# DLRM tower on one core: the gathers of a tile also wait for the pair products of the tile before in their buffer

## The diff under test

In `gather_tile`, a second wait follows the one on the turned rows. `unit_done` counts gram units of all tiles, two a tile; for tile t of block b the wait is for all units up to those of tile t of block b - 1. For block 0 its value is zero or less for the first tile and the second, and the helper `wait` emits nothing there. Inside the loops it is counted with the loop's register.

```diff
@@ -305,6 +305,8 @@
             def gather_tile(b, late, t):
                 pool.wait_ge(idx_in[t], 16 * (b + 1))
                 wait(pool, group_done, GROUPS * (b - 1) + ROWS_END[t])
+
+                wait(pool, unit_done, UNITS * (TB * (b - 1) + t + 1))
                 pool.sem_inc(tile_open, 1)
                 for k, group in enumerate(ROWS[late]):
                     for j in group:
```

## The computation

```python
e = jnp.stack([tbl_0[ids[:, 0]], ..., tbl_25[ids[:, 25]]], axis=1)
all_emb = jnp.concatenate([bottom_output[:, None, :], e], axis=1)   # 2048 x 27 x 128
gram = jnp.einsum('bfd,bgd->bfg', all_emb, all_emb)
z = gram[:, _TRIU_I, _TRIU_J]                                       # 351 pairs
h = jnp.concatenate([z, r_bottom_output], axis=1)
h = jnp.maximum(h @ W_top1 + b_top1, 0.0)
h = jnp.maximum(h @ W_top2 + b_top2, 0.0)
y = h @ W_top3
```

## Where the time went without the edit

| what | value |
|---|---|
| time, median of 3 runs | 445.62 us (445.32 to 447.46) |
| profiled execution | 445.15 us, span 443.3 us |
| TensorE matmul busy | 333.8 us (75%) |
| GpSimd busy | 321.8 us (73%) |
| VectorE busy | 151.8 us (34%) |
| ScalarE busy | 149.7 us (34%) |
| indirect gathers | 294, 319.0 us busy, mean 1085 ns |
| chain that ended last | GpSimd 58%, issue 19%, DMA 12%, TensorE 7% |
| gathers' transposes (line 344) waiting for a gather's DMA | 70.9 us |

### Profiler output for the unedited kernel

The page is one execution under the profiler, slowest core; times in us unless marked ns, Lnnn a source line. Parts: engine busy times, 40 slices in busy tenths (PEclk is TensorE's granted clock), DMA queues, the critical chain, the costliest instruction groups (busy, mean ns, idle before and its releaser), DMA issues.

```text
span 443.3 us, 13664 instructions
## 1 busy us (share of the span) xinstructions
PE 333.8 (75%) x5850; PEld 293.1 (66%) x5850; DVE 151.8 (34%) x307; ACT 149.7 (34%) x248; POOL 321.8 (73%) x302
## 2 busy tenths in 40 slices
PE   0656567697968959699587977699396976988677
PEld 0556457596768848698387865698286864876466
DVE  4355237507260432508052251507033170421010
ACT  1223443232522252334332342334232432343412
POOL 5778738777777787778777787778777787777520
PEclk9968899799997998799896998989798995999989
DMA  6545834631273213621264212831145212533220
GB/s 168 147 142 144 249 107 130 199 75 43 62 266 76 54 34 123 216 74 30 60 224 121 55 30 63 280 79 40 47 153 189 71 36 62 172 85 115 63 72 9
DMA packets 40205, 48.36 MB, mean 109 GB/s; under 512 B 21428, under 2 KB 31898, under 8 KB 39280
## 3 DMA queue, kind: packets, MB, share of 16 engines
q1 hardware_dynamic: 30640, 28.59, 20.3%
q0 software_dynamic: 9536, 19.35, 16.7%
HBM read 37.41 MB, written 10.49 MB: 108 GB/s over the span
## 4 chain that ended last, share of the span: by engine, by line
POOL 58%; issue 19%; DMA 12%; PE 7%; ACT 2%; DVE 1%; SPq 1%; POOLq 0%
POOL rows L313 58%; DMA raw<-tbl 9%; PE turn_ps L358 3%; DMA rows<-tbl,idx 2%; PE mlp_ps L401 1%; DVE parts L577 1%; PE mlp_ps L412 1%; ACT parts L519 1%; PE gram_ps L372 1%; PE turn_ps L344 1%; PE mlp_ps L387 0%; DMA idx<-idx_rows 0%; ACT feat L474 0%; SPq L272 0%; PE mlp_ps L418 0%
## 5 line engine op out<-in xcount | busy, mean ns | idle before, releaser
L313 POOL DMA_INDIRECT rows<-tbl,idx x294 | 319.0, 1085 | 98.7 <-issue 88.4
L358 PE MATMUL turn_ps<-onehot,parts 125*128 125x256 f32 x976 | 139.5, 306 | 17.9 <-DVE parts L577 17.9
L358 PEld LDWEIGHTS turn_ps<-onehot,parts 125*128 125x128 f32 x976 | 132.7, 214 | 20.3 <-DVE parts L577 10.8
L463 ACT ACTIVATE feat<-turn_ps 128x512 f32<-128x512 f32 (+2 forms) x96 | 83.2, 912 | 92.4 <-PE turn_ps L344 92.4
L559 DVE TENSOR_SCALAR onehot<-ids,const 125x512 fp32r<-125x512 f16 (+1 forms) x256 | 102.5, 474 | 25.7 <-PE turn_ps L358 24.6
L344 PE MATMUL turn_ps<-const,rows 128*128 128x128 f32 x310 | 54.0, 300 | 71.5 <-DMA rows<-tbl,idx 70.9
L570 DVE COPY gram<-gram_ps 128x432 f32<-128x432 f32 x32 | 29.4, 924 | 220.3 <-PE gram_ps L372 220.3
L344 PEld LDWEIGHTS turn_ps<-const,rows 128*128 128x128 f32 x310 | 37.9, 151 | 81.1 <-issue 68.4
L372 PE MATMUL gram_ps<-feat 128*32 128x27 f32 x4096 | 56.6, 198 | 14.5 <-issue 8.3
L372 PEld LDWEIGHTS gram_ps<-feat 128*32 128x32 f32 x4096 | 48.2, 112 | 28.3 <-issue 24.7
L474 ACT ACTIVATE feat<-turn_ps 128x256 f32<-128x256 f32 (+1 forms) x64 | 33.1, 620 | 86.9 <-PE turn_ps L358 86.9
(11 more groups left out here) (16 smaller groups left out, 41.2 us busy)
## 6 DMA issues: line engine op xcount, KB each, us to landing
ids<-idx_cols SPq DMA_DIRECT2D x7, 1024.0 KB
scratch<-gram SPq DMA_DIRECT2D x7, 864.0 KB, 4.0
rows<-tbl,idx POOLq DMA_INDIRECT x294, 2.5
raw<-tbl SPq DMA_DIRECT2D x8, 500.0 KB
scratch<-gram SPq DMA_DIRECT2D x7, 416.0 KB, 5.3
pairs<-scratch SPq DMA_DIRECT2D x84, 29.2 KB
rows<-bottom SPq DMA_DIRECT2D x16, 64.0 KB
scratch_last<-gram SPq DMA_DIRECT2D x2, 432.0 KB, 2.9
```

The costliest lines, as they stand in the source:

```text
L313: pool.indirect_dma_start(rows[t][:, j, :], None, tables[TABLE_AT[j - 1]], bass.IndirectOffsetOnAxis(ap=idx[t][:, j - 1:j], axis=0)).then_ ...
L358: last = pe.matmul(turn_ps[:, n % RING, 2 * a:2 * a + 2, :], parts[:, x, m, c, :], onehot[g % HOT][:, c, a * NB:(a + 1) * NB], start=(c == ...
L463: act.activation(feat[t][:, :, :, group.start:group.stop].rearrange("d q s f -> d f s q"), turn_ps[:, n % RING, 0:len(group), :].rearrange ...
```

## Timing with the edit

The kernel now needs 0.65% more time.

The changed kernel takes 449.98 us (median of 42 runs, 445.52 to 453.60), and the kernel before, in 42 runs with the three shown above among them, 447.78 us (442.35 to 452.20). The ratio is 1.0065, with a 95% interval of 1.0045 to 1.0086: slower by 0.65%. The medians differ by 2.20 us (0.5%); the ratio leaves each kernel's slowest runs out and the medians do not, and since this kernel's runs spread over 10 us both are given. The profiled execution of the changed kernel took 452.23 us (span 450.4), more than its median, so only what differs at the place of the change is read from it directly.

What follows compares the result with a forecast made beforehand. The prediction took GpSimd's chain of 294 gathers to set the pace; a start 2.5 to 3.0 us later, counted as 2.6, added to 445.6 gave 448.2 us, range 446.8 to 449.5.

Steps and rivals of the forecast that it cites:

- Which wait bites, and why only once: Added wait binds only at tile 0 of block 1: unit ends 63.31, gather started 61.09 us; next block 10 us spare.
- The size of the delay: At block 1's first gather: 2.2 us until the unit's end plus 0.3 to 0.8 us to the gather, 2.5 to 3.0 us.
- The sum's 2.6 us: Delay of GpSimd's start at block 1, claimed to reach the kernel's end whole and added as 2.6 us.
- The base of the sum: The time of the kernel before, taken as 445.6 us, to which the delay was added.
- VectorE's part: VectorE's work beside block 1's first gathers stays in place in time, so nothing of the delay is given back.
- the work of other engines does not move the end: Between block 1's pause and the last gather, only GpSimd delays move the end, by the same amount.
- the gathers which VectorE stretches stay stretched: At the start of block 1, gathers VectorE lengthened, one to 4.05 us, keep that length after the change.
- the kernel would lose nothing if they did not: Strongest way to no loss: later gathers meet less VectorE work, 3.1 us saved, end about 445.1 us; no separate chance given.

## Afterwards

### Why the prediction had the loss right and the time too low

**Main cause.** The kernel is slower (449.98 against 447.78 us) because one pause of GpSimd, ahead of its first gather for block 1, grew: that gather started at 64.71 in place of 61.09 us. GpSimd sets the pace of the kernel: apart from this pause, its 294 gathers follow each other at a fixed 0.3 us, so what is lost there arrives at the end, but for what VectorE's work adds or gives back (below). The wait put at this one tile alone gave the same start as the whole change (64.74 us) and a slower kernel, 448.28 against 444.60 us. The wait put at all other tiles gave a start at 61.20 us and a ratio of 0.9987 (0.9933 to 1.0040), no loss. With seven eighths of the one-hot work cut from both kernels behind block 0, the change made 416.89 into 419.51 us: 2.62 us, its cost with least disturbance.

**Which wait bites, and why only once: right.** The prediction read that the second pair-product unit of the first tile ended 2.2 us behind the start of the gather that would wait for it, and a block later 10 us ahead. In the changed kernel the first ended at 63.88 and the gather started at 64.71; a block later it ended at 107.11 and the gather came at 120.16 after a gap of 0.31 us. When that later unit was done, GpSimd still had almost 13 us of the other tile's gathers to make. At the start it had none left: before the change, block 0's gathers were all made by 54.2 us, when TensorE had only just got the last part of the tables (53.4 us) for its lookups, which come ahead of the pair products.

**The size of the delay: 2.5 to 3.0 us forecast, 3.4 to 3.7 us seen at the gather, 2.2 to 2.9 us in the time.** The 2.2 us are the difference of the medians, the 2.9 us the ratio's 0.65%. The forecast of the gather's start was short, for two reasons. From the unit's end to the gather took 0.81 to 0.91 us in the four traces that wait on gram units there, where 0.3 to 0.8 was allowed. And the unit itself ended at 63.83 to 64.03 us in the three traces that wait on the second unit, where the trace of before had 63.31; the traces without a wait on that unit have 62.5 to 64.1, so this is how executions differ. Not all of the lag reaches the end: with the one-hot work cut, 3.42 us at the first gather were 2.88 us at the last and 2.62 us in the median times. The sum's 2.6 us came out right, and in part by luck: the delay at the gather was larger than forecast, and some of it came back, which the prediction had ruled out.

**The base of the sum: the step that failed.** The forecast added 2.6 us to 445.6, the median of three runs. Over 42 runs the same kernel has a median of 447.78 us, 2.2 us higher, and goes from 442.35 to 452.20; with this base the same sum gives 450.4 us. The three runs happened to lie low. In two later sets, on two chips, the kernel before had medians of 444.60 and 436.75 us. The measured 449.98 us lies 0.5 us above a range (446.8 to 449.5) that was narrower than the spread of the kernel's own runs. The ratio, 448.2 / 445.6 = 1.0058, is inside the measured interval, 1.0045 to 1.0086. A range for an absolute time has to hold the error of its base too, and three values that lie within 2.2 us of each other did not show it.

**VectorE's part: partly wrong.** The prediction held that the work of other engines does not move the end, that the gathers which VectorE stretches stay stretched, and that the kernel would lose nothing if they did not. The first is false: with seven eighths of the one-hot work cut behind block 0, the kernel before fell from 436.75 to 416.89 us on one chip, though GpSimd made the same gathers. The second held in block 1, where a gather took 4.05 us before and after. Behind it, the same batch of sixteen one-hot tensors let four gathers through in one trace and two in another, and a tile's gathers were busy 19.4 or 21.8 us by that. With the wait one unit further on, the start moved 4.25 us further back and the time by only 1.2 us, since that start missed most of a batch: the tile's 22.6 us of gathers became 20.0. So in any one execution a delay here arrives at the end only give or take such steps of about 2.5 us. That is where most of this kernel's spread comes from as far as the runs go: with an eighth of the one-hot work the runs lay within 1.4 us, where the kernel before went from 433.27 to 440.12 us on the same chip.

The Trainium skill, SBUF — State Buffer, section "SBUF: two separate sides", says that VectorE in some of its modes and GpSimd take a pair of ports from each other for a whole instruction, and that a transfer issued by GpSimd is then held since it can't write its descriptors. The traces agree with it for the end of the stretched gathers: all 27 that took over 3 us, in the five traces with all of the one-hot work, ended 0.11 to 0.13 us behind the end of a run of VectorE's one-hot instructions, and the page gives about 115 ns in "A bandwidth-pool intuition that's wrong (but worth ruling out)". A hold of one instruction is not what they show, though: a gather of 4.84 us lasted through about eleven of the batch's instructions (0.40 us each). Nor does the offset of its start decide the outcome by itself. These two lines are from the same trace of before as the four gathers that got through in block 1:

```profile
152.99 6.42 DVE L559 TENSOR_SCALAR onehot<-ids,const 125x512 fp32r<-125x512 f16 x16 [0.16 <-DVE ids L547]
154.69 4.84 POOL L313 DMA_INDIRECT rows<-tbl,idx  x1 [0.30 <-issue]
```

There the second gather beside the batch started 1.70 us behind its start and took 4.84 us; in block 1 one started at the same 1.70 us and took 1.28. Over the five traces, of 17 gathers at 1.70 us (among the batches that the timeline shows whole) eight were held to the end and nine slipped through, while all ten that started 2.50 us behind the batch's start were held, for 4.05 us. Both outcomes stand in the trace of before, so the 2.4 us more that the changed kernel's gathers took in block 1 are not shown to come with the change. What decides between the two outcomes at 1.70 us stays open.

### What to carry to other kernels

Before a wait is added to an engine that sets the pace, look at each place in the program where it is met, and above all at the first rounds: a wait with 10 us to spare in the steady state can bind once at the start, and on such an engine once is enough to pay in full. When the effect sought is half a per cent, compare ratios, and get the spread of the kernel before from more than three runs; if a side effect moves single runs by as much, cut it from both kernels alike and compare those.

### What the runs showed of the hardware

- A GpSimd indirect gather of 128 rows takes 0.94 us and is followed by 0.30 us; beside VectorE's one-hot batches (16 `tensor_scalar` in 6.43 us) single ones take up to 4.84 us, and the 27 over 3 us ended 0.11 to 0.13 us behind the last of a run of these. No gather behind block 0 took over 1.0 us without one-hot tensors or the cast of indices beside it.
- At the same offset of 1.70 us from the batch's start, a gather took 4.84 us in eight cases (as at 111.26 us in the changed kernel) and 1.28 us in nine (as at 107.33 us in the kernel before); at an offset of 2.50 us it took 4.05 us in ten of ten.
- From the end of TensorE's last product of the awaited unit to the start of GpSimd's gather: 0.81 to 0.91 us in four traces (as 63.88 to 64.71 us in the changed kernel).
- The same kernel's median was 447.78, 444.60 and 436.75 us in three sets of runs, the last two of them on two different chips.
